# Turning the routing coefficients of a mixture-of-experts FFN in one block, and spreading them in sixteen transfers

## The chip, the cores and the metric

The kernel runs on one core of a Trainium2 chip. The metric is the device time of one execution in microseconds (us). PE is TensorE (PEld its weight loads), ACT is ScalarE, DVE is VectorE, POOL is GpSimd, and SP is the engine from whose queue most DMAs are issued.

## What is computed

Sixteen batches of 512 tokens with 128 channels go through softmax attention, an FFN, linear attention and the same FFN again, each on the layer-normed input and added to it. The change touches the FFN alone, which runs twice:

```python
shared_out = silu(x @ shared_gate) * (x @ shared_up) @ shared_down
router_probs = softmax(x @ router)                     # 8 experts
topk_probs, topk_idx = top_k(router_probs, 2)
coef = sum(one_hot(topk_idx, 8) * topk_probs[..., None], axis=2)   # token x expert, two entries not zero
gate = einsum('th,ehd->etd', x, experts_gate)          # d = 64
up = einsum('th,ehd->etd', x, experts_up)
expert_out = einsum('etd,edh->eth', silu(gate) * up, experts_down)
routed = einsum('eth,te->th', expert_out, coef)
x = x + routed + shared_out
```

All eight experts are computed for every token; `coef` weighs them, and is zero for six of the eight.

## The kernel before

**Stages.** Softmax attention comes first, then the FFN (`emit_ffn` with tag 1), linear attention, and the FFN again (tag 3). The order of each engine's instructions is written out by hand and is fixed when the kernel is built; engines wait for one another by semaphores alone. Each stage starts the first steps of the next one: the routing of batch 0 of an FFN is made in the attention before it.

**Tiling of the FFN.** A batch e is 512 tokens. Its hidden units stand on partitions and its tokens on columns, in five chunks n: chunks 0 to 3 hold two experts each (64 partitions for each), chunk 4 is the shared expert. For a chunk, PE computes gate and up (`gate_and_up`, L1199 and L1202), ACT the silu (`silu_tile`, L1018), DVE the product (`gate_tile`, L1122) and, for chunks 0 to 3, the product with the coefficients (`weigh_tile`, L1129), and PE the down projection (`down`, L1212). `down` of a chunk comes two chunks after its gate and up.

**The way of the coefficients.** `weigh_tile` needs, on each of 128 partitions, the 512 coefficients of that partition's expert, one for each token. They are made with tokens on partitions: `route_step` (DVE, ten small steps k, with k = 5 to 9 of batch e + 1 right behind `weigh_tile` of chunk 0 of batch e) ends with step 9 (L1112), which copies `coef_one` (128 tokens x 4 token tiles j x 8 experts) into `coef`, each expert sixteen times over, so that each token tile is a square of 128 x 128. `turn_coefficients` (PE, L1188) transposes the four squares into the bank `ps_coef`; now a row is an expert, with 512 tokens along it. `rows_out` (ACT, L1011; for batch 0 of tag 1 `rows_out_by_vector` on DVE, L1068) copies the bank to `coef_rows`, of which there is one buffer. `spread_rows` (SP, L960) issues eight DMAs, one for each expert, that copy its sixteen rows onto the 64 partitions of that expert in `coef_all`, which has two buffers. All eight count one semaphore, `spread`.

**The order around it.** In one iteration of batch e, PE runs gate and up of chunk 0, down of chunk 3 of the batch before, the transposes of the normed x of batch e + 2 (L1173), gate and up 1, down 4 of the batch before, `turn_coefficients` of e + 1, gate and up 2, down 0, the router's logits of e + 2 (L1179), gate and up 3, down 1, gate and up 4, down 2. `rows_out` of e + 1 stands on ACT between the silus of chunks 1 and 2, and waits for the turn and for all DMAs that read `coef_rows` for the batch before. The exponentials of e + 2, with a table load ahead and one behind, stand between the silus of chunks 3 and 4.

Of the kernel before, what the change touches and what calls it, by code (L numbers as in the profile page):

```python
# [18 lines left out]
ACT = mybir.ActivationFunctionType  # L19
# [3 lines left out]
NB, T, C = 16, 512, 128  # L23
H, D = 16, 8
TILES = T // 128
# [4 lines left out]
E, ED = 8, 64  # L30
# [851 lines left out]
def emit_ffn(nc, g, tag, banks, big, out=None):  # L882
# [4 lines left out]
    CH = 5  # L887
    PR = 4
    ROUTE = 10
    SPREADS = 16 * E  # L890
    with ExitStack() as ctx:
        sb = lambda name, shape, dt=F32: ctx.enter_context(nc.sbuf_tensor(f"f{tag}_{name}", shape, dt))
        ps = lambda name, shape, dt=F32: ctx.enter_context(nc.psum_tensor(f"f{tag}_{name}", shape, dt))
        sem = lambda name: g.ctx.enter_context(nc.semaphore(f"f{tag}_{name}"))
        silu, hidden = big
        coef_all = sb("coef_all", [128, 2, PR, T])
# [14 lines left out]
        ties = sb("ties", [128, TILES, E, E])  # L911
        rank = sb("rank", [128, TILES, E])

        COPIES = 16
        coef_one = sb("coef_one", [128, TILES, E])
        coef = sb("coef", [128, TILES, COPIES, E])
        coef_rows = sb("coef_rows", [128, T])

        bank = {name: ps("ps_" + name, [128, T]) for name in banks}
        ps_gate, ps_up = [bank["gate0"], bank["gate1"]], [bank["up0"], bank["up1"]]  # L920
# [1 line left out]
        ps_out, ps_turn, ps_logits, ps_coef = [bank["out0"], bank["out1"]], bank["turn"], bank["turn"], bank["coef"]  # L922
# [11 lines left out]
        silu_done = sem("silu_done")  # L934
        gated_done = sem("gated_done")
        weighted = sem("weighted")
        spread = sem("spread")
        down_done = sem("down_done")
        x_added = sem("x_added")
        logits_done = sem("logits_done")  # L940
# [4 lines left out]
        coef_turned = sem("coef_turned")  # L945
        coef_rows_done = sem("coef_rows_done")

        f = Common()
# [5 lines left out]
        def spread_rows(sp, e):  # L954
            sp.wait_ge(coef_rows_done, e + 1)
            if e >= 2:
                sp.wait_ge(weighted, PR * (e - 1))
            for x in range(E):
                r, n = x % 2, x // 2
                sp.dma_start(coef_all[64 * r:64 * r + 64, e % 2, n, :],  # L960
                             coef_rows[x::E, :].unsqueeze(1).to_broadcast([COPIES, 64 // COPIES, T]))\
                    .then_inc(spread, 16)

        def sync(sp):
            ends = (0, 4, 8, 12, 14, 15, 16)
            spread_rows(sp, 0)
            for e in range(NB + 1):
                if e + 1 < NB:
                    spread_rows(sp, e + 1)
                if out is not None and e in ends[1:]:  # L970
                    at = ends.index(e)
                    sp.wait_ge(x_added, e)
                    sp.dma_start(out.rearrange("b (j p) c -> p b j c", p=128)[:, ends[at - 1]:e],
                                 g.x_all[:, ends[at - 1]:e]).then_inc(out_stored, 16)
            if out is not None:
                sp.wait_ge(out_stored, 16 * (len(ends) - 1))
# [30 lines left out]
        def rows_out(act, e):  # L1007
            act.wait_ge(coef_turned, e + 1)
            if e:
                act.wait_ge(spread, SPREADS * e)  # L1010
            act.activation(coef_rows[:, :], ps_coef[:, :], ACT.Copy).then_inc(coef_rows_done, 1)  # L1011

        def silu_tile(act, e, n):
            at = CH * e + n
# [5 lines left out]
        def scalar(act):  # L1020
            for e in range(NB):
                for n in range(CH):
                    if n == 1 and e + 2 < NB:
                        normed_out(act, e + 2)
                    if n == 2 and e + 1 < NB:
                        rows_out(act, e + 1)
                    if n == 4 and e + 2 < NB:
                        exponentials(act, e + 2)
                    silu_tile(act, e, n)
                    if out is None:  # L1030
                        g.linear.prepare_on_scalar(act, e, n)
# [33 lines left out]

        def rows_out_by_vector(dve, e):
            dve.wait_ge(coef_turned, e + 1)
            dve.tensor_copy(coef_rows[:, :], ps_coef[:, :]).then_inc(coef_rows_done, 1)  # L1068

        def shift_logits(dve, e):  # L1070
            dve.wait_ge(logits_done, e + 1)
# [8 lines left out]
        def route_step(dve, e, k):  # L1080
            each = prob[:, :, :].unsqueeze(3).to_broadcast([128, TILES, E, E])
            other = prob[:, :, :].unsqueeze(2).to_broadcast([128, TILES, E, E])
            if k == 0:
                dve.wait_ge(exps_done, e + 1)
                ins = dve.tensor_reduce(total[:, :], exps[:, :, :], axis=AX.X, op=ALU.add)
            else:
                dve.wait_ge(route, ROUTE * e + k)
            if k == 1:
                ins = dve.reciprocal(inv_total[:, :], total[:, :])
            if k == 2:  # L1090
                ins = dve.tensor_tensor(prob[:, :, :], exps[:, :, :],
                                        inv_total[:, :].unsqueeze(2).to_broadcast([128, TILES, E]), ALU.mult)
            if k == 3:
                ins = dve.tensor_tensor(equal[:, :, :, :], other, each, ALU.is_equal)
            if k == 4:
                ins = dve.tensor_tensor(ties[:, :, :, :].rearrange("p j e f -> p j (e f)"),
                                        equal[:, :, :, :].rearrange("p j e f -> p j (e f)"),
                                        g.earlier[:, :, :].rearrange("p e f -> p (e f)").unsqueeze(1)
                                        .to_broadcast([128, TILES, E * E]), ALU.mult)
            if k == 5:  # L1100
                ins = dve.tensor_tensor(above[:, :, :, :], other, each, ALU.is_gt)
            if k == 6:
                ins = dve.tensor_tensor(above[:, :, :, :], above[:, :, :, :], ties[:, :, :, :], ALU.add)
            if k == 7:
                ins = dve.tensor_reduce(rank[:, :, :], above[:, :, :, :], axis=AX.X, op=ALU.add)
            if k == 8:
                ins = dve.scalar_tensor_tensor(out=coef_one[:, :, :], in0=rank[:, :, :], scalar=1.5,
                                               in1=prob[:, :, :], op0=ALU.is_lt, op1=ALU.mult)
            if k == 9:
                if e:  # L1110
                    dve.wait_ge(coef_turned, e)
                ins = dve.tensor_copy(coef[:, :, :, :],  # L1112
                                      coef_one[:, :, :].unsqueeze(2).to_broadcast([128, TILES, COPIES, E]))
            ins.then_inc(route, 1)

        def gate_tile(dve, e, n):
# [6 lines left out]
                .then_inc(gated_done, 1)  # L1123

        def weigh_tile(dve, e, n):
            if n == 0:
                dve.wait_ge(spread, SPREADS * (e + 1))
            dve.wait_ge(gated_done, CH * e + n + 1)
            dve.tensor_tensor(hidden[:, n, :], hidden[:, n, :], coef_all[:, e % 2, n, :], ALU.mult)\  # L1129
                .then_inc(weighted, 1)  # L1130
# [52 lines left out]
        def turn_coefficients(pe, e):  # L1183
            pe.wait_ge(route, ROUTE * (e + 1))
            if e:
                pe.wait_ge(coef_rows_done, e)
            for j in range(TILES):
                last = pe.transpose(ps_coef[:, 128 * j:128 * j + 128],  # L1188
                                    coef[:, j].rearrange("p n e -> p (n e)"), g.ident[:, :])
            last.then_inc(coef_turned, 1)  # L1190

        def gate_and_up(pe, e, n):
            at = CH * e + n
# [23 lines left out]
        def tensor(pe):  # L1217
            for e in range(NB + 1):
                for n in range(CH):
# [16 lines left out]
                    if out is None:  # L1236
                        g.linear.prepare_on_tensor(pe, e, n)

        f.spread_rows, f.deviations = spread_rows, deviations
        f.normed_out, f.exponentials, f.rows_out = normed_out, exponentials, rows_out  # L1240
        f.clear, f.norm, f.shift_logits, f.route_step = clear, norm, shift_logits, route_step
# [627 lines left out]
def hybrid_kernel(nc, x, a_w, a_b, b_w, b_b, out_w, out_b, proj, router, gate, up, down, s_gate, s_up, s_down, out):  # L1869
# [5 lines left out]
    with ExitStack() as ctx:  # L1875
# [5 lines left out]
        with ExitStack() as third:  # L1881
            values = allocate_linear_values(nc, third)
            with ExitStack() as over:
                over.enter_context(nc.sbuf_tensor("ffn_memory", [128, FFN_BYTES // 4], F32))
                big = (over.enter_context(nc.sbuf_tensor("f_silu", [128, 2, T], F32)),
                       over.enter_context(nc.sbuf_tensor("f_hidden", [128, 5, T], F32)))
            g.ffn1 = emit_ffn(nc, g, 1, ("turn", "out0", "coef", "gate1", "gate0", "up0", "up1", "out1"), big)
            g.ffn3 = emit_ffn(nc, g, 3, ("turn", "out0", "coef", "gate0", "gate1", "up0", "up1", "out1"), big, out=out)
            third.enter_context(nc.sbuf_tensor("ffn_memory_again", [128, FFN_BYTES // 4], F32))
            g.linear = emit_linear_attention(nc, g, values)  # L1890
# [62 lines left out]
```

## Time and profile before

| | us |
|---|---|
| median of 3 runs (1594.67 to 1600.8) | 1597.21 |
| the profiled execution | 1597.35 |
| its span, first to last instruction | 1595.6 |
| PE busy in the span | 1511.3 (95%) |
| DVE busy | 1209.8 (76%) |
| ACT busy | 893.5 (56%) |

The busy share is a mean over stages. What the change is worth is read from the two FFN stages, about 637 to 890 us and 1354 to 1596 us of the span: which engine never waits there, what its instructions for the coefficients take, and how much room there is before each thing that is waited for. The views used are the busy time of stretches, the waits, the chain of work that ended last, and the timeline of a single batch.

### The profile page before, as it was taken

The page shows a single profiled execution, that of the slowest core. Times are in us where ns is not written, and L with a number is a line of the kernel's source. Part 1 is how long each engine was busy: PE and PEld are TensorE (multiplying, and loading weights), DVE is VectorE, ACT ScalarE, POOL GpSimd, SP SyncE. Part 2 cuts the span into 40 slices and gives each one's busy share as a digit, 9 for nine tenths or more (in the row PEclk, how much of TensorE's full clock was granted, in tenths as well). Part 3 has the DMA queues.
Part 4 walks back from the last instruction along what each step waited for, and adds up shares of the span by engine and source line. Part 5 has one row for each costly group of instructions (what it writes and reads, how often), then busy time and mean ns, then how long its engine had stood idle before and what let it go on. Part 6 is the DMA issues. An engine that isn't in the chain of part 4 may idle for free.

```text
span 1595.6 us, 43980 instructions
## 1 busy us (share of the span) xinstructions
PE 1511.3 (95%) x16999; PEld 917.9 (58%) x16999; DVE 1209.8 (76%) x4155; ACT 893.5 (56%) x1452; POOL 361.6 (23%) x532
## 2 busy tenths in 40 slices
PE   4999999999999998999998999999999996999999
PEld 1444444444444443566665577777777765666666
DVE  3899999999999885688886566666666655888885
ACT  2477777777777765444443455555555552444442
POOL 3245444444455433100001000000000001100000
PEclk9999999999999998999998999999999997999999
DMA  3433222222222211232232000000000001233332
GB/s 94 126 89 96 74 71 66 73 71 69 62 66 71 75 37 28 54 80 65 69 80 53 2 3 3 3 3 3 3 3 3 3 3 28 66 94 80 99 88 80
DMA packets 80461, 85.11 MB, mean 53 GB/s; under 512 B 12188, under 2 KB 62332, under 8 KB 80252
## 3 DMA queue, kind: packets, MB, share of 16 engines
q1 hardware_dynamic: 78212, 81.01, 19.1%
q8 instruction: 135, 2.21, 0.6%
q10 hardware_dynamic: 2040, 1.28, 0.3%
q14 instruction: 74, 0.61, 0.1%
HBM read 5.87 MB, written 4.19 MB: 6 GB/s over the span
## 4 chain that ended last, share of the span: by engine, by line
PE 80%; DVE 9%; issue 4%; ACT 3%; POOL 2%; SPq 2%; DMA 0%; DVEq 0%; POOLq 0%
PE f_ps_out L1212 8%; PE f_ps_gate L1199 8%; PE ps_pv L767 8%; PE f_ps_up L1202 8%; PE ps_max L703 7%; PE l_ps_attn L1693 6%; PE ps_exp L729 5%; PE l_ps_feat L1648 4%; PE l_ps_pv L1716 4%; DVE probs L579 3%; PE f_ps_turn L1179 2%; PE l_ps_pv L1742 1%; PE l_ps_pv L1727 1%; PE l_ps_feat L1645 1%; ACT probs L495 1%
## 5 line engine op out<-in xcount | busy, mean ns | idle before, releaser
L579 DVE CUSTOM_DVE_ANT_0 probs<-ps_max,mask_neg 128x512 bf16<-128x512 f32 (+3 forms) x1024 | 448.4, 482 | 54.5 <-PE ps_max L703 54.3
L495 ACT ACTIVATE probs<-ps_exp 128x512 f32<-128x512 f32 x640 | 348.0, 601 | 150.5 <-PE ps_exp L729 139.8
L703 PE MATMUL ps_max<-k_stack,q_stack 72*128 72x512 bf16 (+3 forms) x1024 | 256.7, 315 | 19.5 <-DVE row_max L579 13.8
L1505 DVE TENSOR_TENSOR l_attn<-l_ps_attn,causal 128x1024 f32<-128x1024 f32 x128 | 156.7, 1224 | 139.1 <-PE l_ps_attn L1693 137.4
L729 PE MATMUL ps_exp<-q_stack,k_stack 75*128 75x512 bf16 (+3 forms) x1024 | 248.2, 306 | 3.9 <-ACT probs L495 3.8
L1212 PEld LDWEIGHTS f_ps_out<-w_down,f_hidden 128*128 128x128 f32 x1280 | 168.3, 192 | 77.1 <-issue 76.6
L1018 ACT ACTIVATE f_silu<-f_ps_gate 128x512 f32<-128x512 f32 x160 | 95.6, 598 | 161.5 <-PE f_ps_gate L1199 161.0
L703 PEld LDWEIGHTS ps_max<-k_stack,q_stack 72*128 72x128 bf16 x1024 | 80.3, 99 | 169.8 <-DVE row_max L579 107.1
L451 POOL TENSOR_SCALAR_AFFINE_SELECT probs<-probs 128x768 f32<-128x768 f32 x128 | 111.2, 869 | 286.7 <-ACT probs L495 286.7
L1122 DVE TENSOR_TENSOR f_hidden<-f_ps_up,f_silu 128x512 f32<-128x512 f32 x160 | 110.0, 688 | 83.5 <-PE f_ps_up L1202 54.6
L767 PE MATMUL ps_pv<-probs,v_aug 128*32 128x512 f32 (+3 forms) x2048 | 168.5, 448 | 1.3 <-POOL probs L454 0.7
L1199 PE MATMUL f_ps_gate<-f_xn_t,w_gate 128*128 128x512 f32 x320 | 169.3, 611 | 0.0
L1212 PE MATMUL f_ps_out<-w_down,f_hidden 128*128 128x128 f32 x1280 | 169.0, 275 | 0.0
L1202 PE MATMUL f_ps_up<-f_xn_t,w_up 128*128 128x512 f32 x320 | 165.9, 600 | 0.0
L1693 PEld LDWEIGHTS l_ps_attn<-l_query_feat,l_key_feat 64*64 64x64 f32 x4096 | 96.3, 134 | 59.1 <-DVE l_attn L1505 33.4
L1693 PE MATMUL l_ps_attn<-l_query_feat,l_key_feat 64*64 64x128 f32 (+1 forms) x4096 | 115.9, 251 | 8.0 <-DVE l_attn L1505 7.0
L729 PEld LDWEIGHTS ps_exp<-q_stack,k_stack 75*128 75x128 bf16 x1024 | 90.8, 100 | 37.5 <-ACT probs L495 12.3
L767 PEld LDWEIGHTS ps_pv<-probs,v_aug 128*32 128x32 f32 x2048 | 54.2, 110 | 94.5 <-issue 85.3
L1202 PEld LDWEIGHTS f_ps_up<-f_xn_t,w_up 128*128 128x128 f32 x320 | 61.7, 193 | 78.4 <-issue 77.9
L982 POOL TENSOR_SCALAR f_ln_var<-f_ln_mv 128x4 f32<-128x4 f32 x32 | 6.2, 194 | 402.5 <-DVE f_ln_mv L1045 402.4
L1129 DVE TENSOR_TENSOR f_hidden<-f_hidden,f_coef_all 128x512 f32<-128x512 f32 x128 | 88.6, 692 | 6.6
L1419 ACT ACTIVATE l_query_feat<-l_ps_feat 128x1024 f32<-128x1024 f32 x62 | 60.1, 1021 | 59.2 <-PE l_ps_feat L1648 59.2
(153 smaller groups left out, 2176.9 us busy)
## 6 DMA issues: line engine op xcount, KB each, us to landing
f_coef_all<-f_coef_rows SPq DMA_DIRECT2D x256, 128.0 KB, 2.4
q_stack<-parts SPq DMA_DIRECT2D x288, 64.0 KB
k_stack<-parts SPq DMA_DIRECT2D x285, 64.0 KB
out_x<-x_all SPq DMA_DIRECT2D x3, 1024.0 KB, 5.9
x_all<-in_L_attn_a_x SPq DMA_DIRECT2D x3, 256.0 KB, 2.7
q_stack<-max_rows ACTq DMA_DIRECT2D x32, 24.0 KB
out_x<-x_all SPq DMA_DIRECT2D x1, 512.0 KB, 4.4
out_x<-x_all SPq DMA_DIRECT2D x2, 256.0 KB, 2.3
```

The lines of the kernel that those rows point to most:

```text
L451: pool.affine_select(out=d012, in_=d012, pattern=[[0, 6], [1, 128]], **tri)\
L495: act.activation(dst, src, ACT.Exp, scale=SCALE).then_inc(exp_done, 1)
L579: return dve.tensor_tensor_reduce(summed_rows((PP * p + n) % 3)[:, col:col + w], bank[:, col:col + w], g.mask_neg[:, T - w:T], 1.0, LOWEST ...
L703: return pe.matmul(bank[:, col:col + 128 * (j + 1)], qs[0:ROWS, hl, 128 * j:128 * j + 128], ks[0:ROWS, hl, 0:128 * (j + 1)], start=True, s ...
L729: return pe.matmul(bank[:, col:col + T - 128 * j], ks[0:MROWS, hl, 128 * j:128 * j + 128], qs[0:MROWS, hl, 128 * j:T], start=True, stop=True)
L767: last = pe.matmul(ps_pv[32 * c:32 * c + 32, 128 * j:T], v_aug[b % 2][:, j, HL * f + 2 * c + r, :], probs[:, quad % 2, c, COLS[j]:COLS[j] ...
L1122: dve.tensor_tensor(hidden[:, n, :], ps_up[at % 2][:, :], silu[:, at % 2, :], ALU.mult)\
L1199: pe.matmul(ps_gate[at % 2][:, :], g.w_gate[:, n, :], xt, start=True, stop=True).then_inc(gate_done, 1)
L1202: pe.matmul(ps_up[at % 2][:, :], g.w_up[:, n, :], xt, start=True, stop=True).then_inc(up_done, 1)
L1212: last = pe.matmul(ps_out[e % 2][:, 128 * j:128 * j + 128], hidden[:, n, 128 * j:128 * j + 128], g.w_down[:, n, :], start=(n == 0 and j == ...
L1505: dve.tensor_tensor(attn[:, u % 2, k].rearrange("p r (j s) t -> p (r j) (s t)", s=2), ps_attn[:, :, :].rearrange("p r (j t) -> p (r j) t", ...
L1693: last = pe.matmul(ps_attn[place, r, seen], key_feat[at, u % 2, k, keys], query_feat[at, u % 2, k, seen], start=True, stop=True)
```

## The change

`coef` now holds each coefficient four times instead of sixteen, and all four token tiles stand in one square of 128 tokens x 128, whose columns are ordered (r, copy, tile j, chunk n), with expert = 2n + r. It is transposed once. After it a row is one expert of one token tile, with 128 tokens along it. The copy that fills `coef` becomes two instructions of 64 columns each, `rows_out` copies 128 columns instead of 512, and sixteen DMAs, one for each chunk and token tile, each take eight rows of 512 bytes and write 128 partitions x 128 columns of `coef_all`. `spread` becomes four semaphores, one for each chunk; `weigh_tile` waits for its chunk's, and `rows_out` for all four.

```diff
-    SPREADS = 16 * E
+    SPREADS = 16 * TILES
...
-        COPIES = 16
+        COPIES = 4
...
-        coef = sb("coef", [128, TILES, COPIES, E])
-        coef_rows = sb("coef_rows", [128, T])
+        coef = sb("coef", [128, 2, COPIES, TILES, PR])
+        coef_rows = sb("coef_rows", [128, 128])
...
-        spread = sem("spread")
+        spread = [sem(f"spread{n}") for n in range(PR)]
...
-            for x in range(E):
-                r, n = x % 2, x // 2
-                sp.dma_start(coef_all[64 * r:64 * r + 64, e % 2, n, :],
-                             coef_rows[x::E, :].unsqueeze(1).to_broadcast([COPIES, 64 // COPIES, T]))\
-                    .then_inc(spread, 16)
+            for n in range(PR):
+                for j in range(TILES):
+                    sp.dma_start(coef_all[:, e % 2, n, 128 * j:128 * j + 128],
+                                 coef_rows[PR * j + n::PR * TILES, :].unsqueeze(1)
+                                 .to_broadcast([2 * COPIES, 64 // COPIES, 128])).then_inc(spread[n], 16)
...
             if e:
-                act.wait_ge(spread, SPREADS * e)
-            act.activation(coef_rows[:, :], ps_coef[:, :], ACT.Copy).then_inc(coef_rows_done, 1)
+                for n in range(PR):
+                    act.wait_ge(spread[n], SPREADS * e)
+            act.activation(coef_rows[:, :], ps_coef[:, 0:128], ACT.Copy).then_inc(coef_rows_done, 1)
...
-                ins = dve.tensor_copy(coef[:, :, :, :],
-                                      coef_one[:, :, :].unsqueeze(2).to_broadcast([128, TILES, COPIES, E]))
+                one = coef_one[:, :, :].rearrange("p j (n r) -> p r j n", r=2)
+                for r in range(2):
+                    ins = dve.tensor_copy(coef[:, r], one[:, r].unsqueeze(1).to_broadcast([128, COPIES, TILES, PR]))
...
-            if n == 0:
-                dve.wait_ge(spread, SPREADS * (e + 1))
+            dve.wait_ge(spread[n], SPREADS * (e + 1))
...
-            for j in range(TILES):
-                last = pe.transpose(ps_coef[:, 128 * j:128 * j + 128],
-                                    coef[:, j].rearrange("p n e -> p (n e)"), g.ident[:, :])
-            last.then_inc(coef_turned, 1)
+            pe.transpose(ps_coef[:, 0:128], coef[:, :, :, :, :].rearrange("p r c j n -> p (r c j n)"), g.ident[:, :])\
+                .then_inc(coef_turned, 1)
```

On PE, in the second iteration of the first FFN, with the line numbers of each kernel ("-" before, "+" now); a MATMUL row is a transpose where its operand is `ident`:

```order
 L1212 MATMUL f_ps_out<-w_down,f_hidden 128x128 [waits f1_gated_done]
 L1212 MATMUL f_ps_out<-w_down,f_hidden 128x128 x3
-L1188 MATMUL f_ps_coef<-ident,f_coef 128x128 [waits f1_coef_rows_done,f1_route]
-L1188 MATMUL f_ps_coef<-ident,f_coef 128x128 x3
+L1189 MATMUL f_ps_coef<-ident,f_coef 128x128 [waits f1_coef_rows_done,f1_route]
 L1199 MATMUL f_ps_gate<-f_xn_t,w_gate 128x512 [waits f1_silu_done]
 L1202 MATMUL f_ps_up<-f_xn_t,w_up 128x512 [waits f1_gated_done]
```

Four transposes between down of chunk 4 and gate of chunk 2 became one; nothing changed its place.

On SP, the DMAs of the first FFN's first two batches, the kernel before and then the changed one (destination partitions x 1 x columns):

```order
154 L960 DMA f1_coef_all<-f1_coef_rows 64x1x512 [waits f1_coef_rows_done]
155 L960 DMA f1_coef_all<-f1_coef_rows 64x1x512 x7
156 L960 DMA f1_coef_all<-f1_coef_rows 64x1x512 [waits f1_coef_rows_done]
157 L960 DMA f1_coef_all<-f1_coef_rows 64x1x512 x7
```

```order
154 L961 DMA f1_coef_all<-f1_coef_rows 128x1x128 [waits f1_coef_rows_done]
155 L961 DMA f1_coef_all<-f1_coef_rows 128x1x128 x15
156 L961 DMA f1_coef_all<-f1_coef_rows 128x1x128 [waits f1_coef_rows_done]
157 L961 DMA f1_coef_all<-f1_coef_rows 128x1x128 x15
```

A batch has sixteen DMAs of 64 KB in place of eight of 128 KB; the first still waits for `rows_out`.

## Rows read from the trace of the kernel before

**Rows 1.** The page: busy time, share of the span and instructions of each engine

```profile
PE 1511.3 (95%) x16999; PEld 917.9 (58%) x16999; DVE 1209.8 (76%) x4155; ACT 893.5 (56%) x1452; POOL 361.6 (23%) x532
```

**Rows 2.** Stretches of both FFNs and one batch: length, PE busy (instructions), clock, DMA share

```profile
665.00:842.00 177.00, 177.00 (x908) 1.00 0.28 72
1377.00:1569.00 192.00, 191.93 (x983) 1.00 0.34 88
```

```profile
694.04:708.86 14.82, 14.82 (x78) 1.00 0.28 72
```

**Rows 3.** Waits in 665 to 842 us: who for whom, us in total, times, longest

```profile
PEld f_ps_out L1212 <- issue: 28.7, 120, 0.2
```

**Rows 4.** Chain that ended last, 700 to 716 us: start, us, what

```profile
709.02 0.44 PE f_ps_coef L1188 x4
```

**Rows 5.** Timeline, 700 to 722 us: start, us, engine, line [idle before, releaser]

```profile
702.50 0.60 ACT L1018 ACTIVATE f_silu<-f_ps_gate 128x512 f32<-128x512 f32 x1
703.13 0.69 DVE L1122 TENSOR_TENSOR f_hidden<-f_ps_up,f_silu 128x512 f32<-128x512 f32 x1 [0.72 <-ACT f_silu L1018]
...
705.98 0.69 DVE L1129 TENSOR_TENSOR f_hidden<-f_hidden,f_coef_all 128x512 f32<-128x512 f32 x1
...
708.18 0.43 DVE L1112 COPY f_coef<-f_coef_one 128x512 f32<-128x512 f32 x1
...
708.75 0.47 PEld L1188 LDWEIGHTS f_ps_coef<-ident,f_coef 128*128 128x128 f32 x4
...
714.78 0.69 DVE L1122 TENSOR_TENSOR f_hidden<-f_ps_up,f_silu 128x512 f32<-128x512 f32 x1 [0.97 <-PE f_ps_up L1202]
```

**Rows 6.** The same chain at the turns that stand behind a wait

```profile
622.59 0.45 PE f_ps_coef L1188 x4
...
623.07 0.69 DVE f_coef_rows L1068
...
647.85 0.86 PE f_ps_coef L1188 x4
```

```profile
863.96 1.12 PE f_ps_coef L1188 x4
```

```profile
1340.17 0.63 PE f_ps_coef L1188 x4
...
1348.19 0.59 ACT f_coef_rows L1011
...
1361.53 0.66 PE f_ps_coef L1188 x4
```

**Rows 7.** SP's DMAs by line (ns min/median/max; issue to landing) and in its timeline

```profile
L960 SPq DMA_DIRECT2D f_coef_all<-f_coef_rows x256: 529/596/1483, 623.8 to 1574.5; - x128
...
DMA to landing us min/median/max: 2.3/2.4/3.6
```

```profile
710.12 5.05 SPq L960 DMA_DIRECT2D f_coef_all<-f_coef_rows  x8
```

```profile
1575.18 18.09 SPq L973 DMA_DIRECT2D out_x<-x_all  x3
```

```profile
28.91 5.83 SPq L386 DMA_DIRECT2D q_stack<-parts  x9
```

```profile
L367 SPq DMA_DIRECT2D k_stack<-max_rows x4: 698/715/852, 8.4 to 10.8; - x4
```

**Rows 8.** ACT's timeline, 722 to 726 us

```profile
724.31 0.60 ACT L1011 ACTIVATE f_coef_rows<-f_ps_coef 128x512 f32<-128x512 f32 x1 [1.59 <-PE f_ps_coef L1188]
```

**Rows 9.** Two stretches: length, clock, mean busy share of the 16 DMA engines, GB/s

```profile
303.00:308.00 5.00, 1.00 0.37 106
711.30:712.60 1.30, 1.00 0.80 202
```

**Rows 10.** Groups of 665 to 842 us by form: busy us, mean ns

```profile
L1040 DVE BATCH_NORM_STATS2 f_ln_stats<-x_all 128x6 f32<-128x128 f32 x48 | 10.4, 280 | 0.0
...
L1005 ACT ACTIVATE f_exps<-f_shifted 128x32 f32<-128x32 f32 x12 | 2.8, 230 | 0.1
```

More of the change, by code:

```diff
@@ L1067, in rows_out_by_vector @@
             dve.wait_ge(coef_turned, e + 1)
-            dve.tensor_copy(coef_rows[:, :], ps_coef[:, :]).then_inc(coef_rows_done, 1)
+            dve.tensor_copy(coef_rows[:, :], ps_coef[:, 0:128]).then_inc(coef_rows_done, 1)
         def shift_logits(dve, e):
```

## The prediction

> **What bounds the kernel now.** I read the page first: PE is busy 95% of the span and DVE 76% [rows 1], which says little about a single stage. The busy time of stretches decides it. Through the middle of the first FFN PE is busy 177.00 of 177.00 us, in the second 191.93 of 192.00, at the full granted clock [rows 2]. "Busy" alone could be matmuls that overlap a wait, so the waits come next: in the first stretch the reader is to see that no weight load and no matmul waits for another engine; the longest entry of PE's own is "issue", 0.2 us each [rows 3]. A batch takes 14.82 us, every one of them [rows 2]. So in the FFNs PE sets the pace, and time taken off PE comes off the period, as long as nobody else becomes late. What the others have left is read from one batch's timeline [rows 5, 8], and the turns of the coefficients that stand outside the steady part from the chain [rows 6].
>
> **Three transposes fewer.** The four take 0.44 us of the chain [rows 4], 0.11 each, so three are 0.33 us. There are 32 turns. Batches 2 to 14 of the first FFN and 2 to 15 of the second are in the steady part: 27 x 0.33 = 8.9 us. Four turns stand on the chain behind a wait of PE, at 647.85, 863.96, 1340.17 and 1361.53, where the four last 0.63 to 1.12 us with their end included [rows 6]. The wait itself isn't shortened, what follows the transposes is: at least 0.33 each (1.3), at most three quarters of the whole (2.5). I take 1.5. The 32nd turn, batch 0 of the first FFN at 622.59, is on the chain with the DVE copy of the rows behind it [rows 6]; see next.
>
> **A quarter of the rows copied.** On ACT 128 x 512 takes 0.60 us [rows 8] and 128 x 32 takes 0.23 [rows 10]; a line through both gives 0.30 for 128 x 128, so 0.3 less. ACT sits idle for 1.59 us before it [rows 8], so in the steady part this is worth nothing to the end. It is on the chain twice: at 1348.19, ahead of work that PE waits for, 0.3; and at 623.07 on DVE, where 0.69 falls by some 0.4, with 0.33 from the transposes ahead of it [rows 6]. The piece at 623.07 leads into attention work in which ACT's and POOL's waits could take some back: 0 to 0.7, and I take 0.7 since the chain runs straight through it.
>
> **The coefficient copy in two.** One copy of 512 columns takes 0.43 [rows 5]. Two of 64 columns have no row here. Below: 0.3, if both cost little more than the smallest. Above: 0.56, two times the 0.28 of a DVE instruction over 128 columns [rows 10]. I take 0.43, no change. This is the one place where PE is nearly waited for: the copy ends at 708.61 and PE's first weight load of the turn is at 708.75, 0.14 us of room [rows 5]. With 0.56 the room is gone exactly; nothing more is lost. And the chain that feeds this copy does not feel the removed work: it starts from gate of chunk 3, goes over the silu, two table loads with the exponentials between them, silu 4 at 702.50, DVE at 703.13, the weighing at 705.98 and routing steps 5 to 9 [rows 5]. The turn lies between the copy and the next gate 3, outside it. PE's own work in that stretch stays as it was, so the 0.14 stays.
>
> **More waits.** `weigh_tile` of chunks 1 to 3 gets one more wait. Chunk 0 already has it. From the end of the gate product to the start of the weighing I estimate some 0.06 us for it, three times a batch. DVE has 0.97 us idle before the gate product of chunk 3, shrinking to 0.64 with the shorter period, and 0.72 before that of chunk 4 [rows 5], so 0.2 is covered. On ACT `rows_out` gets three more waits, say 0.2 us, against 1.59 idle. Both at nothing; if that cover were gone, 0.2 us x 29 = 6 us.
>
> **Sixteen DMAs on SP.** Eight take 5.05 us to issue, one each 0.64 [rows 7]. What SP does besides is wait, so the issue time itself is free, until the loop closes: `coef_rows` has one buffer, and `rows_out` of the next batch waits for all sixteen to land. The loop is: copy 0.3 + its waits 0.2, fifteen issue steps, issue to landing 2.4 [rows 7]. For the step, the nearest row is the stack's DMAs, also 64 KB with a different shape on the two sides: nine in 5.83, so 0.65 [rows 7]. Loop: 0.5 + 15 x 0.65 + 2.4 = 12.7 us, against a new period of 14.49. It closes with 1.8 us to spare. Chunk 0 lands after four DMAs, chunk 3 after sixteen, and each is weighed over 9 us after that; their semaphores cost nothing. The second FFN's stores of the output stand behind the spreads on SP and start 5 us later; the last spread now ends near 1580 instead of 1575.18 [rows 7], and only the store of batches 12 and 13 stands right behind it. The two stores that end the kernel wait for DVE's additions, which come later still, so this costs nothing.
>
> **Can the DMA engines keep that step?** During a spread the sixteen DMA engines are busy 0.80 of the time [rows 9]: 0.80 x 16 x 0.64 = 8.2 us of engine time per DMA of 128 KB. The stack's DMAs of 64 KB: 0.37 x 16 x 0.65 = 3.8 us [rows 9]. I take some 4 us for the new ones, also 64 KB. Over sixteen engines that is 0.25 us, far under the step.
>
> The page "DMA: Bandwidth & Descriptors" of the Trainium skill (section "Why a DMA increments its semaphore by 16 and not by 1") speaks against this: a DMA from SP's queue is split over the largest number of engines, at most 16, that divides the outermost size of both sides. The eight source rows would then put each new DMA on eight engines. By that rule the step of the DMA engines would be 4 / 8 = 0.5 us, still under 0.65, and the sum stays as it is, with less room.
>
> **The sum.** 8.9 + 1.5 + 0.3 + 0.7 = 11.4 us off the profiled execution's 1597.35, so 1585.9. The median of the runs is 0.14 lower: 1585.8, 0.7% less than before. A measurement here can tell about 0.5% (8 us) from no change, that is 1589.2.
>
> **Rival 1, slower: the spread's loop becomes the bound.** The step decides: 0.5 + 15 s + 2.4 exceeds 14.49 from s = 0.77 us on. Then `rows_out` is held by its own predecessor's DMAs, the silu of chunk 2 behind it, and PE. For it: a DMA whose issue took 0.70 to 0.85 us stands in the trace [rows 7], and if the new DMAs cost the engines what the old ones do (8.2 us, as many bytes at half the row but twice the rows) and run on eight engines, s = 1.0. Against it: the stack's DMAs of the same size keep 0.65, and the bytes are half. With s = 0.85 the period is 15.65, 0.83 over the present one, for some 29 batches: +24 us less the 2.5 of the single turns, 1619. With s = 1.0 it is 17.9, +89 us, 1684. Chance 0.08.
>
> **Rival 2: DVE takes part of it.** If the two copies together take 0.7 instead of 0.43, PE waits 0.13 us at each turn, 27 x 0.13 = 3.5: 1589.3. If the added waits move the chain of chunks 3 and 4 too, as much again: 1592.8. For it: 0.14 us of room is the smallest in the batch, and DVE is the second busiest. Against it: the copy moves a quarter of the columns. Chance 0.1, half of it still over 0.5% faster.
>
> **Rival 3: it does not do what it says.** The transposes are short and PE's gate matmul behind them may start no earlier, since the silu and the gate product that it waits for are released by PE's earlier work. Against it: if PE's starts hung on what PE had just released, idle time would stand somewhere in 177 us, and none does [rows 2]. It would give 1597. Chance 0.04.
>
> **How the numbers follow.** Forecast 0.78, rival 1 0.08, rival 2 0.1, rival 3 0.04. The likeliest case alone spans 1584.5 (single turns at 2.5, a little from the copies) to 1587.5 (single turns at 1.3, nothing at 623, one microsecond of jitter). With rival 2 the range is 1583 to 1593, which leaves out rivals 1 and 3. Faster by over 0.5%: 0.78 + 0.05 = 0.83. Within 0.5%: 0.05 + 0.04 = 0.09. Slower: 0.08.
>
> **What would show it.** Right: a period of 14.49 us in both FFNs, PE still never waiting; four chain pieces of L1188 at 0.44 turned into one of 0.11; issues of 0.6 us and a step of 0.65; ACT's wait before `rows_out` still ended by PE and not by a DMA. Wrong: PE waiting for DVE at the turn (rival 2); `rows_out` released by DMA, SP issuing or the DMA engines busy through the whole period (rival 1); a period of 14.82 with a new gap behind the turn (rival 3).

## The result and the profile after

The changed kernel takes 1584.03 us in the median of 5 runs (1581.87 to 1584.86). The kernel before, run beside it, took 1594.67 in the median of 5 (1592.68 to 1600.8). The ratio is 0.992, 95% interval 0.9905 to 0.9934. Measured once more beside the kernel before, it was 0.9931 (0.9915 to 0.9946), so the gain is some 11 to 13 us. The profiled execution fell from 1597.35 to 1584.32 us, its span from 1595.6 to 1582.5. One execution in the experiments below, of the kernel that waits for all sixteen transfers, took 2455.18 us at a mean granted clock of 0.556, and is left out of every comparison.

First the answers to [rows 2]: stretches of both FFNs and one batch of the changed kernel (length, PE busy with its instructions, clock, DMA share, GB/s).

```profile
665.00:837.00 172.00, 172.00 (x863) 1.00 0.30 73
1365.00:1550.00 185.00, 185.00 (x933) 1.00 0.36 90
```

```profile
691.02:705.51 14.49, 14.49 (x74) 1.00 0.30 73
```

PE is still never idle in either stretch, and a batch takes 14.49 us instead of 14.82, the time from one turn (PE's transposes of the coefficients) to the next. The waits of the first stretch (who for whom, us in total, times, longest) answer to [rows 3]; what PE's loads wait for is still "issue", and `rows_out` still waits for PE and not for a DMA.

```profile
PEld f_ps_out L1212 <- issue: 28.5, 119, 0.2
...
ACT f_coef_rows L1013 <- PE f_ps_coef L1189: 15.1, 12, 1.3
```

The chain that ended last, where [rows 4] had 0.44 for four transposes:

```profile
690.71 0.11 PE f_ps_coef L1189
```

The timeline of a batch, beside [rows 5] and [rows 8]:

```profile
689.86 0.30 DVE L1116 COPY f_coef<-f_coef_one 128x64 f32<-128x64 f32 x2
...
690.43 0.14 PEld L1189 LDWEIGHTS f_ps_coef<-ident,f_coef 128*128 128x128 f32 x1
...
690.85 0.28 ACT L1013 ACTIVATE f_coef_rows<-f_ps_coef 128x128 f32<-128x128 f32 x1 [1.26 <-PE f_ps_coef L1189]
...
696.13 0.69 DVE L1125 TENSOR_TENSOR f_hidden<-f_ps_up,f_silu 128x512 f32<-128x512 f32 x1 [0.98 <-PE f_ps_up L1202]
```

The two copies together take 0.30 us where the one took 0.43, and end at 690.16, 0.27 ahead of PE's weight load: the room at the turn has grown from 0.14 to 0.27. The idle time ahead of the gate product of chunk 3, 0.98, is no less than the 0.97 of [rows 5], where the prediction looked for 0.64. But that row is of an odd batch: the twelve waits of the stretch were 15.3 us before, 1.31 in the others, and are 11.7 now, so this idle time did shrink by the 0.33.

The transfers (instructions of the line in ns, SP's timeline, then a stretch in the middle of a spread), beside [rows 7] and [rows 9]:

```profile
L961 SPq DMA_DIRECT2D f_coef_all<-f_coef_rows x512: 589/589/1305, 622.5 to 1566.3; - x171
```

```profile
691.15 10.08 SPq L961 DMA_DIRECT2D f_coef_all<-f_coef_rows  x16
```

```profile
692.40:700.00 7.60, 1.00 0.42 103
```

Sixteen issues take 10.08 us, 0.63 a step. The DMA engines are busy 0.42 of the time: 0.42 x 16 x 0.63 = 4.2 us of engine time for a transfer of 64 KB. The packets on the page of the profile tell how many engines a transfer uses. Before:

```profile
DMA packets 80461, 85.11 MB, mean 53 GB/s; under 512 B 12188, under 2 KB 62332, under 8 KB 80252
```

and after:

```profile
DMA packets 129615, 85.12 MB, mean 54 GB/s; under 512 B 12188, under 2 KB 127868, under 8 KB 129404
```

The rows of data grew by 512 x 128 - 256 x 64 = 49,152, and all packets by 49,154. The packets under 512 B are 12,188 in both, though there are twice as many transfers.

The page "DMA: Bandwidth & Descriptors" of the Trainium skill (section "Why a DMA increments its semaphore by 16 and not by 1") says that each engine which takes part in a DMA ends its share with a write to the semaphore, and that their number is the largest, at most 16, that divides the outermost size of both sides: sixteen before, eight now. The count agrees: 512 transfers make as many small packets as 256 did, so half as many engines each. With eight engines the 4.2 us are an estimated 0.53 us of each engine, under the step of 0.63, but not far.

**Where the time went.** From the starts of the turns in the two traces, in us:

| stretch of the trace | before | after | less |
|---|---|---|---|
| start to the turn of batch 0, first FFN | 622.43 | 621.85 | 0.58 |
| to the turn of batch 1 | 25.42 | 25.17 | 0.25 |
| to the turn of batch 2 | 16.56 | 14.54 | 2.02 |
| to the turn of batch 14 (12 periods) | 177.80 | 173.87 | 3.93 |
| to the turn of batch 15 | 21.75 | 21.29 | 0.46 |
| to the turn of batch 0, second FFN | 476.22 | 475.82 | 0.39 |
| to the turn of batch 1 | 21.36 | 20.99 | 0.37 |
| to the turn of batch 2 | 14.87 | 14.55 | 0.33 |
| to the turn of batch 14 (12 periods) | 177.80 | 173.87 | 3.93 |
| to the turn of batch 15 | 14.62 | 14.16 | 0.46 |
| to the end of the span | 26.80 | 26.45 | 0.35 |

From the turn of batch 1 of the first FFN on, each stretch lost 0.33 to 0.46 for each turn in it, but for one that lost 2.02, taken up below. A second pair of traces gives the same in these stretches within 0.06. It does not in the first two: there the second trace of the changed kernel is 0.43 and 0.72 us the longer one. The second of them took 25.42 and 24.46 us in the two traces of before, at a mean granted clock of 0.87 and 0.93, so executions of one kernel differ there by more than the change could give.

### The profile page after: what moved, and what is told of

It reads as the page before. It is cut to its first block, busy times and chain, and to the rows that moved or that the text cites. A ratio compares the mean times of both kernels' runs of the same rounds, so it can differ in the third digit from the quotient of the medians.

```text
span 1582.5 us, 44202 instructions
## 1 busy us (share of the span) xinstructions
PE 1496.9 (95%) x16903; PEld 905.7 (57%) x16903; DVE 1204.9 (76%) x4187; ACT 882.9 (56%) x1452; POOL 360.8 (23%) x532
## 2 busy tenths in 40 slices
DMA packets 129615, 85.12 MB, mean 54 GB/s; under 512 B 12188, under 2 KB 127868, under 8 KB 129404
## 4 chain that ended last, share of the span: by engine, by line
PE 79%; DVE 9%; issue 4%; ACT 3%; SPq 2%; POOL 2%; DMA 0%; DVEq 0%; POOLq 0%; ACTq 0%
PE f_ps_out L1212 9%; PE f_ps_gate L1199 9%; PE f_ps_up L1202 8%; PE ps_pv L767 8%; PE l_ps_attn L1693 6%; PE ps_max L703 6%; PE ps_exp L729 5%; PE l_ps_feat L1648 4%; PE l_ps_pv L1716 4%; DVE probs L579 3%; PE f_ps_turn L1181 2%; PE l_ps_pv L1742 1%; PE l_ps_pv L1727 1%; ACT probs L495 1%; PE l_ps_feat L1645 1%
## 5 line engine op out<-in xcount | busy, mean ns | idle before, releaser
L1131 DVE TENSOR_TENSOR f_hidden<-f_hidden,f_coef_all 128x512 f32<-128x512 f32 x128 | 88.7, 693 | 13.3
```

## The experiments

**Four transposes in the changed kernel.**

```diff
-            pe.transpose(ps_coef[:, 0:128], coef[...], g.ident[:, :])
+            for j in range(TILES):
+                last = pe.transpose(ps_coef[:, 128 * j:128 * j + 128], coef[...], g.ident[:, :])
```

> The changed kernel with four transposes per turn instead of one: the same square is transposed three more times, into columns of the bank that nobody reads. Everything else (copies, sixteen transfers, waits by chunk) stays as changed. Theory (PE sets the pace in both FFNs, and the three transposes removed are nearly all of the gain): a batch takes 14.82 us again, a turn 0.44 us of the chain, and the kernel loses some 10 us of the 12.7 us gained, ratio to the kernel before 0.998 to 1.000. Rival (the gain is from the shorter copies, or from how the engines meet): the period stays near 14.49 and the ratio near 0.992.

Measured: 1594.71 us, ratio 0.9986 (0.997 to 1.0001). A batch is back at 14.82 us, a turn at 0.44 of the chain:

```profile
692.25:707.07 14.82, 14.82 (x78) 1.00 0.30 72
```

```profile
692.42 0.44 PE f_ps_coef L1190 x4
```

Sixteen transfers, short copies and waits by chunk are all still there; without the shorter turn they are worth about 2 us by the ratio, and its interval reaches from 5 us to nothing.

**One transpose in the kernel before.**

```diff
-            for j in range(TILES):
+            for j in range(1):
                 last = pe.transpose(ps_coef[:, 128 * j:128 * j + 128], ...)
...
-            act.activation(coef_rows[:, :], ps_coef[:, :], ACT.Copy)
+            act.activation(coef_rows as 4 x 128, ps_coef[:, 0:128] read four times, ACT.Copy)
```

> The kernel before with one transpose per turn instead of four, and nothing else: the three other token tiles of the coefficients are left out, and the copy of the rows, still 512 columns long, reads the one square four times. Eight transfers, one semaphore. Theory: a period of 14.49 us, and 9 to 11 us less than before, ratio 0.993 to 0.994; what is missing to 0.992 is the shorter copies at the two places where they stand on the chain. Rival: the removed transposes are filled with waits unless the copies are shorter too, so the ratio is 0.997 or more.

Measured: 1584.4 us, ratio 0.9927 (0.9906 to 0.9948), a batch at 14.49:

```profile
690.00:704.49 14.49, 14.49 (x76) 1.00 0.28 72
```

The two runs together: the three transposes are the gain, as far as the intervals tell, taken alone and given back alone. The 512-column copies that this kernel keeps cost nothing that the intervals show. The stretch in which the prediction put 0.3 us on ACT's copy, between the turns of batches 0 and 1 of the second FFN, takes 21.01 us with this long copy and 20.99 and 20.93 in two traces of the changed kernel.

**Waiting for all sixteen at chunk 0.**

```diff
-            dve.wait_ge(spread[n], SPREADS * (e + 1))
+            if n == 0:
+                for m in range(PR):
+                    dve.wait_ge(spread[m], SPREADS * (e + 1))
```

> The changed kernel with the weighing of chunk 0 waiting for all sixteen transfers, and chunks 1 to 3 for none, as the kernel before waited for its eight. In the changed kernel the last packet of a spread starts 11.8 us after rows_out starts, and chunk 0 is weighed 11.3 us after it. Theory: the transfers land some 12.1 us after rows_out, so DVE waits 0.8 us at chunk 0, the routing steps behind it and the next turn are late by that less 0.27 us of room, and PE waits some 0.5 us a batch: period near 15.0, 14 us more than the changed kernel, ratio 1.000 to 1.003. Rival (waiting by chunk is worth nothing, since the transfers have long landed): ratio 0.992.

Measured: 1612.66 to 1617.55 us, ratio 1.0116 (1.0088 to 1.0144), so slower than the kernel before and some 31 us over the changed one, twice what was expected.

> Once more the changed kernel with chunk 0 waiting for all sixteen transfers, for its trace. Timed, it took 31 us more than the changed kernel where 14 were expected. Theory now: the wait closes a second loop, from rows_out over the last landing (12.1 us), the weighing of chunk 0 (0.7) and routing steps 5 to 9 (2.2) to the next turn and rows_out (0.5): 15.5 us, which is the period. The trace shows then DVE waiting for a DMA at L1131 and PE waiting for DVE at the turn. Rival: the first reckoning, a period near 15.0 with the rest lost elsewhere.

Measured: 1614.89 us. From batch 2 to 14 the 12 periods take 185.29 us, 15.44 each, and PE is idle 8.79 us of it:

```profile
665.38:850.67 185.29, 176.50 (x877) 1.00 0.28 69
```

The chain that ended last, from the last transfer of a batch to the first of the next:

```profile
706.34 2.38 DMA f_coef_all<-f_coef_rows
708.94 0.69 DVE f_hidden L1133
709.63 0.35 DVE f_above L1103
710.00 0.44 DVE f_above L1105
710.46 0.43 DVE f_rank L1107
710.91 0.20 DVE f_coef_one L1109
711.12 0.24 issue
711.36 0.31 DVE f_coef L1116 x2
711.72 0.34 PE f_ps_coef L1191
712.08 0.29 ACT f_coef_rows L1013
712.38 0.59 SPq L961
```

The first reckoning took the wait as a delay of DVE against PE. It closes a loop instead: sixteen issues, the landing, the weighing of chunk 0, the routing of the next batch behind it on DVE, the turn, the copy of the rows, and the issues again. The part shown, from 706.34 to 712.38, is 6.04 us, and fifteen steps of 0.63 make the rest: 15.5, as the second reckoning said. The splitting of the semaphore by chunk is what keeps the sixteen transfers free; at a period of 14.49 us they could not stand with the old wait.

**24 transfers.**

```diff
+    PIECES = (1, 1, 2, 2)
...
+                    w = 128 // PIECES[n]
+                    for k in range(PIECES[n]):
+                        sp.dma_start(coef_all[:, e % 2, n, 128 * j + w * k:128 * j + w * k + w], ...)
```

> The changed kernel with the transfers of chunks 2 and 3 split in two halves of 64 columns each: 24 transfers instead of 16, the same bytes. Theory (SP's step of 0.633 us times the number, closed through the one buffer of rows): loop 0.3 + 23 x 0.633 + 2.3 = 17.2 us, longer than the 14.49 us that PE needs, so rows_out waits for a DMA and the period is 17.2: 28 x 2.7 = 76 us more than the changed kernel, ratio 1.04. Rival (only the bytes or the engines' time count, and the same bytes in more pieces cost nothing to the end): ratio 0.992.

Measured: 1654.9 us, ratio 1.0365 (1.034 to 1.0391). What `rows_out` waits for has changed:

```profile
  DMA f_coef_all<-f_coef_rows: 234.2, 28
  PE f_ps_coef L1192: 2.9, 1
```

and one round of the chain reads 23 steps of SP, then

```profile
712.87 2.01 DMA f_coef_all<-f_coef_rows
714.99 0.29 ACT f_coef_rows L1016
715.29 0.59 SPq L964
...
729.83 2.02 DMA f_coef_all<-f_coef_rows
731.95 0.29 ACT f_coef_rows L1016
```

From one `rows_out` to the next are 16.96 us: 23 x 0.633 and 2.4 besides. This is the loop of the prediction's first rival, closed by more steps and not by longer ones. By the same figures sixteen transfers need 15 x 0.633 + 2.4 = 11.9, with 2.6 us to spare.

**24 transfers with two buffers of rows.**

```diff
-        coef_rows = sb("coef_rows", [128, 128])
+        coef_rows = sb("coef_rows", [128, 2, 128])
...
-            if e:
-                for n in range(PR):
-                    act.wait_ge(spread[n], SPREADS[n] * e)
+            if e >= 2:
+                for n in range(2):
+                    act.wait_ge(spread[e % 2][n], SPREADS[n] * (e // 2))
```

> The 24 transfers of the run before it, with two buffers of rows in place of one, so that rows_out waits for the transfers of the batch before the last. Semaphores go by pairs of chunks and by parity of the batch. Theory (the wait through the one buffer is what cost 60 us): it goes, and what is left is SP's own step, 24 x 0.633 = 15.2 us against PE's 14.49, so a period of 15.2 and some 20 us more than the changed kernel: 1604 us, ratio 1.005. Rival (the small transfers themselves are too slow for the DMA engines): nothing changes, ratio 1.036.

Measured: 1613.27 us, ratio 1.0105 (1.0088 to 1.0122). The twelve periods from batch 2 to 14 take 181.80 us in the first FFN, where the first three are still 14.49 each, and 189.28 in the second; those that nothing else disturbs are 15.2, SP's own step times 24. Of the 71 us that 24 transfers cost (1654.9 - 1584.0), 42 were the wait through the one buffer (1654.9 - 1613.3), and SP's step is most of the rest. The kernel is still 9 us slower than expected, and the trace shows where: three batches of the second FFN take 17.61, 18.03 and 17.51 us. In each of them SP issues a store of the output, and the three transfers behind it take 1.6 to 2.0, 1.4 and 1.0 us to issue in place of 0.63. In the first of the three (SP's timeline, waits from 1446 to 1453.5 us, and the clock behind them):

```profile
1440.49 0.46 SPq L977 DMA_DIRECT2D out_x<-x_all  x1
1441.05 8.35 SPq L964 DMA_DIRECT2D f_coef_all<-f_coef_rows  x9
```

```profile
PE f_ps_coef L1192 <- DVE f_coef L1119: 2.9, 1, 2.9
DVE f_hidden L1134 <- DMA f_coef_all<-f_coef_rows: 2.5, 1, 2.5
```

```profile
1453.00:1457.00 4.00, 3.97 (x10) 0.58 0.22 51
```

DVE waits for a late transfer, PE for DVE, and PE then works at a lower granted clock for a while. Together the three batches are 7.6 us over 15.2 each, and the batches behind two of them, 16.17 and 16.24, add 2.0. That the stores make the issues late is argued from their place alone; no run moved them.

**20 transfers, one buffer.**

```diff
-    PIECES = (1, 1, 2, 2)
+    PIECES = (1, 1, 1, 2)
```

> The changed kernel with only chunk 3's transfers split in two: 20 transfers, one buffer. With 24 the loop was 16.96 us from one rows_out to the next, 23 steps of 0.633 and 2.4 us besides; with 20 it is 14.43. Theory (a threshold, not a price for each transfer): that is under PE's 14.49, so the period stays 14.49 but for batches in which one issue is late, ratio 0.992 to 0.996. Rival (each added transfer has its price): a third to a half of what 24 cost, 25 us and more, ratio 1.007 or more.

Measured: 1586.29 us, ratio 0.9936 (0.9922 to 0.9951). The waits of the trace, 670 to 830 us:

```profile
ACT f_coef_rows L1016 <- DMA f_coef_all<-f_coef_rows: 12.6, 8, 2.0
...
ACT f_coef_rows L1016 <- PE f_ps_coef L1192: 3.8, 3, 1.3
```

`rows_out` is already released by a DMA more often than by PE, and the period is 14.49 all the same: the loop of 14.43 us stands right at PE's. Only the last four periods of the second FFN are longer, 14.54 to 14.80. It is a threshold, and four transfers more than sixteen cost some 2 us, where eight more cost 71.

**Routing 0.7 us later on DVE.**

```diff
+                for i in range(2):
+                    dve.tensor_tensor(pad[:, i], equal[:, :, :, :], ties[:, :, :, :], ALU.add)
                 one = coef_one[:, :, :].rearrange("p j (n r) -> p r j n", r=2)
```

> The changed kernel with two idle additions over 256 columns on DVE ahead of the copies of the coefficients, 0.45 us each, so that the turn is ready 0.9 us later. In the changed kernel the copies end 0.27 us before PE's first weight load of the turn. Theory (that is all the room there is between DVE's routing and PE): PE waits some 0.6 us at each turn, period 15.1 us, 16 to 18 us more than the changed kernel, ratio 1.002 to 1.004. Rival (DVE has 1.6 us of idle time in a batch, so 0.9 us more is covered): period 14.49, ratio 0.992.

Measured: 1597.92 us, ratio 1.0011 (1.0002 to 1.0021). A batch takes 14.89 us, with PE idle for 0.18 of it in the stretch shown:

```profile
711.30:726.19 14.89, 14.71 (x74) 1.00 0.29 72
```

```profile
709.92 0.76 DVE L1116 TENSOR_TENSOR f_pad<-f_equal,f_ties 128x256 f32<-128x256 f32 x2
710.59 0.29 DVE L1119 COPY f_coef<-f_coef_one 128x64 f32<-128x64 f32 x2
```

The two additions push the copies back by 710.59 - 709.92 = 0.67 us, not 0.9. 0.67 less the room of 0.27 is 0.40, and the period grew by 0.40. The room is as the timeline says, and DVE's idle time elsewhere in the batch does not cover it. 27 such periods are 10.8 us of the 14 that the run takes more than the changed kernel. Another 3.2 are in the one stretch behind the turn of batch 1 of the first FFN, 17.71 us in place of 14.54; the granted clock is 0.50 there from 648.70 to 654.20 us, and so the total came near the expectation with a smaller period than expected.

**Both kernels once more.**

> The changed kernel once more, beside the kernel before. Theory: 11 to 13 us less, ratio near 0.992; the period 14.49 us; and the stretch from the second turn to the third in the first FFN, 16.56 us in the trace of before and 14.54 in the first trace of the changed kernel, is 16.2 again, since the granted clock after PE's wait there falls in some executions and not in others, and is no part of the change. Rival: the changed kernel avoids the low clock there always, and 14.5 comes back; then some 1.7 us of the gain are the clock's.

> The kernel before once more, for a second trace. Theory: a period of 14.82, and the stretch from the second turn to the third 14.9 or 16.6 us, as the clock happens to be granted. Rival (the four transposes are what keep the clock low there): 16.6.

Measured: the changed kernel 1584.67 us, ratio 0.9931 (0.9915 to 0.9946), the kernel before 1595.83. The stretch in question, 644 to 652 us, in the first and the second trace of before, and with four transposes in the changed kernel:

```profile
644.00:652.00 8.00, 5.45 (x15) 0.79 0.14 38
```

```profile
644.00:652.00 8.00, 5.63 (x25) 0.79 0.29 75
```

```profile
644.00:652.00 8.00, 5.89 (x25) 0.79 0.16 41
```

and in the first and the second trace of the changed kernel:

```profile
644.00:652.00 8.00, 5.58 (x27) 1.00 0.16 40
```

```profile
644.00:652.00 8.00, 5.57 (x26) 1.00 0.14 33
```

The period there is 16.56, 16.56 and 16.51 us against 14.54 and 14.55. The chain behind the turn, in the first trace of before and of the changed kernel:

```profile
647.85 0.86 PE f_ps_coef L1188 x4
648.70 1.71 PE f_ps_gate L1199 x2
650.41 1.50 PE f_ps_up L1202 x2
```

```profile
647.02 0.33 PE f_ps_coef L1189
647.35 0.86 PE f_ps_gate L1199 x2
648.21 0.86 PE f_ps_up L1202 x2
```

That is the whole 2.02 us: 0.53 in the turn, and 0.85 + 0.64 = 1.49 in a gate and an up that the change does not touch. Before, they ran at half the granted clock:

```profile
648.20:651.50 3.30, 3.30 (x7) 0.50 0.23 60
```

So it does not look like chance, as was expected: the two traces of each kernel agree. But neither is it plainly the transposes. The kernel before with one transpose has the low clock too (16.23). So have three kernels with one transpose and short copies: the one with 24 transfers and one buffer (16.08), the one that waits for all sixteen (0.50 from 649 to 652 us) and the one with the later routing. It is absent with 20 transfers (14.55) and with 24 and two buffers (14.55). PE's wait ahead of the turn does not tell them apart either: it is 2.42 to 2.43 us where the clock stays up and 2.42 to 2.56 where it falls, but for the later routing with 3.10. What decides is open.

## Where the prediction held, and the step that missed

**What bounds the kernel.** Right: PE without a gap in both FFNs, before and after, and the two runs that move only the transposes move the whole gain, as far as their intervals tell.

**The steady part.** Right to the hundredth: 14.82 to 14.49, and 0.11 us for each transpose; in the table 24 periods gave 7.86 us, 0.328 each. With the three other turns of the steady part it is 9.1 us for the 8.9 of the sum.

**The sum.** 11.4 us was forecast; the two ratios give 12.8 (10.5 to 15.2) and 11.0, and the traces differ by 13.0. The median of 1584.03 lies in the range. But the forecast starts from a median of 1597.21 for the kernel before, and beside the changed kernel that took 1594.67; with the ratio that gives 0.992 x 1594.67 = 1581.9, 1.1 us below the range.

**The step that missed** is the term of the four turns behind a wait. I put 1.5 us on them, with 0.3 more for ACT's copy behind one, and drew 1.3 to 2.5 around the 1.5; the stretches behind them lost 2.02 + 0.39 + 0.37 + 0.33 = 3.1, and 3.2 in the second pair of traces. The term took it that a turn can give back only the time of its own transposes. Behind the turn of batch 1 of the first FFN, gate and up gave back 1.49 us too, since the granted clock stayed at its upper level, 2.4 GHz, where it had been at 1.2 GHz before. Without these 1.49 the term would have been 1.6. The granted clock behind that wait was in no term, rival or bound of the prediction, and why it changed is open.

**The shorter copies of rows.** Not confirmed. 0.3 was put on ACT's copy at 1348.19; the stretch lost 0.37 to 0.42 in all, and the run with the long copies and one transpose lies within 0.1 of it, so the copy gave less than 0.1. 0.7 was put on the piece at 623.07. The chain there no longer runs through DVE's copy, but through ACT's exponentials of the attention and POOL, the work that the prediction named as the possible taker. The stretches before and behind that turn were 0.58 and 0.25 us shorter in the first pair of traces and 0.43 and 0.72 longer in the second, so no run shows the 0.7, and none excludes it.

**The coefficient copy in two.** A little pessimistic: 0.30 instead of 0.43, the lower bound. The second rival's condition, 0.7 us, never came near, and the run with 0.67 us more shows that its price was read rightly.

**The waits.** Right in kind. The weighing of a chunk now starts 0.10 us behind its gate product instead of 0.05 (13.3 and 6.6 us of idle time ahead of 128 weighings). PE waits for it nowhere in the stretch of the first FFN, and 1.2 us in the whole kernel, where it was 0.5.

**Sixteen transfers.** Right in the step, 0.63 for the estimated 0.65, and in the engine time, 4.2 us for the estimated 4; and nothing waits. The first reading, that the 4 us spread over sixteen engines, was wrong: the packets fit eight, with an estimated 0.53 us and not 0.25 for each transfer. The last transfer was issued at 1566.85, not near 1580; that figure left the gain of the change itself out. The loop that was drawn as the first rival is real, and the runs place its edge at 20 transfers.

**The third rival** fell with the first look: 0.33 us of PE's time came off the period whole.

## What to carry to other kernels

Where an engine has no idle time over whole batches, as PE in these FFNs, the instructions taken off it came off the period one for one, as long as the smallest room before anything that it waits for stayed above zero; look up that room first, here 0.14 us. Work moved from that engine to a queue was free up to a threshold. Two things set it: the queue's own step times the number, and the loop, which is the steps plus the landing plus all that must happen before the buffer may be written again. With one buffer the loop is reached first. A wait that is placed earlier than needed can close such a loop through engines that seem unrelated, so split the semaphore when the transfers are split. And where the engine comes out of a wait, compare the granted clock behind it in both kernels: here one such place was worth 1.5 us, as much as the prediction had for all four turns behind a wait.

## What was not expected of the hardware

The clock behind PE's wait of 2.4 to 2.6 us, at the turn of batch 1 of the first FFN, was granted at its upper level in both traces of the changed kernel and at 0.79 of it, as a mean over 8 us, in both of the kernel before. Three transposes less, of 0.1 us each, and copies shorter by some tenths go with 1.5 us on a gate and an up at that place. Other small changes bring the low clock back, with one transpose and with the same wait.
